# The last attention by pairs of heads over two PSUM banks, with its value products four heads at a time

**Profile.** How to read it: one execution, slowest core, us unless ns; L and a number is a source line. 1 busy time by engine, 2 the same in 40 slices (tenths; PEclk the granted TensorE clock), 3 DMA queues, 4 the chain that set the end, 5 groups by cost and what they waited for, 6 DMA issues and landing times. The chain is left out here.

```text
span 713.9 us, 13692 instructions; the slowest of 8 cores (698.0 to 713.9 us)
## 1 busy us (share of the span) xinstructions
PE 611.1 (86%) x5368; PEld 421.8 (59%) x5368; DVE 449.4 (63%) x1056; ACT 295.3 (41%) x614; POOL 224.4 (31%) x198
## 2 busy tenths in 40 slices
PE   3799999979978989898779987699886887998887
PEld 2676767748756868778635556455544444444444
DVE  5686658726664443443868634667654589788965
ACT  1276566622544334330223323133225566657631
POOL 2323062002021111110323420133324378697550
PEclk9899999979999999988979999789988779899999
DMA  7800000001000000000000000000001433333101
GB/s 179 274 5 2 2 2 2 2 0 46 0 3 2 1 2 2 2 1 2 0 1 0 1 0 1 0 1 0 1 1 32 126 100 111 98 90 101 55 1 30
DMA packets 16223, 22.88 MB, mean 32 GB/s; under 512 B 1776, under 2 KB 12400, under 8 KB 16032
## 3 DMA queue, kind: packets, MB, share of 16 engines
q1 hardware_dynamic: 14320, 21.09, 10.1%
q10 hardware_dynamic: 1840, 0.92, 0.4%
HBM read 18.33 MB, written 3.67 MB: 31 GB/s over the span
## 5 line engine op out<-in xcount | busy, mean ns | idle before, releaser
L2493 POOL TENSOR_TENSOR att_w_fix<-att_miss,att_w 128x512 f32<-128x512 f32 x48 | 65.7, 1383 | 29.0 <-DVE att_w L2450 29.0
L1759 ACT ACTIVATE att_prob<-bank,att_low 128x256 f32<-128x256 f32 x128 | 50.4, 477 | 14.5 <-DVE att_low L1609 11.6
L1609 DVE TENSOR_REDUCE att_low<-bank 128x4 f32<-128x1024 f32 x32 | 39.2, 1224 | 23.8 <-PE bank L1848 23.8
L2169 PE MATMUL bank<-att_q_rows,att_k_rows 72*128 72x256 bf16 x256 | 40.1, 289 | 15.8 <-DVE att_miss L2439 9.8
L2771 POOL TENSOR_TENSOR att_moved<-att_masked,att_low 128x392 f32<-128x392 f32 x16 | 13.5, 841 | 108.4 <-DVE att_low L2702 108.4
L2169 PEld LDWEIGHTS bank<-att_q_rows,att_k_rows 72*128 72x128 bf16 x256 | 22.3, 101 | 37.3 <-issue 14.5
L2911 PE MATMUL bank<-fold_vo,att_aT 128*128 128x128 f32 x256 | 36.8, 313 | 7.6 <-issue 4.4
L2911 PEld LDWEIGHTS bank<-fold_vo,att_aT 128*128 128x128 f32 x256 | 35.6, 227 | 9.9 <-issue 8.3
L1842 PE MATMUL bank<-att_k,att_q_heads 64*64 64x256 f32 x512 | 40.2, 389 | 1.4 <-DVE att_q_steps L1567 0.7
L2136 ACT ACTIVATE att_inv<-bank 128x512 f32<-128x512 f32 x64 | 34.8, 599 | 14.1 <-PE bank L2169 14.1
L2307 ACT ACTIVATE att_th<-bank 128x512 f32<-128x512 f32 x24 | 14.3, 598 | 60.8 <-PE bank L2378 53.9
(11 more groups left out here) (416 smaller groups left out, 1419.7 us busy)
## 6 DMA issues: line engine op xcount, KB each, us to landing
att_q_rows<-parts_dram SPq DMA_DIRECT2D x48, 96.0 KB
att_k_rows<-parts_dram SPq DMA_DIRECT2D x48, 96.0 KB
parts_dram<-att_parts SPq DMA_DIRECT2D x7, 384.0 KB, 2.6
wqkv<-in_L_attn_w_qkv_dram SPq DMA_DIRECT2D x1, 1536.0 KB, 11.2
const<-in_const_dram SPq DMA_DIRECT2D x1, 588.0 KB, 5.4
wd<-in_L_ffn_Wd_dram SPq DMA_DIRECT2D x1, 576.0 KB, 7.6
ffn_raw_int<-in_ffn_w_dram SPq DMA_DIRECT2D x1, 576.0 KB, 4.5
x_all<-in_L_attn_x_dram ACTq DMA_DIRECT2D x2, 256.0 KB, 5.1
```

The costliest lines, as they stand in the source:

```text
L1609: dve.tensor_reduce(low[:, u % 2, :], unit_b[u % 2].rearrange("p half two c -> p (half two) c"), AX.X, ALU.max, negate=True).then_inc(low_ ...
L1759: last = act.activation(prob[:, u % 2, two, half, :], unit_b[u % 2][:, half, two, :], ACT.Exp, bias=low[:, u % 2, 2 * half + two:2 * half ...
L2169: last = pe.matmul(banks[e][:, j * S:(j + 1) * S], k_rows[:, kind, 2 * p + e, j * P:(j + 1) * P], q_rows[:, kind, 2 * p + e, :], start=Tru ...
L2493: pool.tensor_tensor(flat(w_fix[:, place % 4]), miss[:, n % 4, :], flat(w[:, n % 6]), ALU.mult).then_inc(w_pool.sem, 1)
```

**Old kernel.**

| what | before |
|---|---|
| time, median of 3 runs | 716.47 us (712.53 to 734.13) |
| profiled execution, its own time | 715.78 us |
| span of its slowest core (core 7) | 713.9 us |
| spans of the 8 cores | 698.0 to 713.9 us |
| busy in the span: TensorE, VectorE, ScalarE, GpSimd | 86%, 63%, 41%, 31% |
| granted TensorE clock, core 7, mean | 0.922 |

**Computes.**

```python
def _L3_attn_ref(x, w_qkv, b_qkv, w_out, b_out):
    H = 16                       # hd = 8, N = 256
    ...
    q = jax.nn.elu(q) + 1
    k = jax.nn.elu(k) + 1
    rot_q = apply_rope(q)
    rot_k = apply_rope(k)
    attn_num = jnp.einsum('bhid,bhjd->bhij', rot_q, rot_k)
    attn_denom = jnp.einsum('bhid,bhjd->bhij', q, k)
    attn_weights = attn_num / attn_denom
    out = jnp.einsum('bhij,bhjd->bhid', attn_weights, v)
    ...
x = x + _L3_attn_ref(_layernorm(x, axis=-1), ...)
x = x + 0.5 * _L3_ffn_ref(_layernorm(x, axis=-1), ...)
```

**Modification.** Two heads of a step now share one tile of two adjoining banks (1024 columns): two such tiles for denominators, one for numerators. Each ScalarE, VectorE and GpSimd instruction of a step covers both heads at once. GpSimd makes the correction of all heads and VectorE none. The value products wait for two steps and then run over four heads, one in each band, all rough terms in one call and all corrections in another. TensorE's order in a step is now denominators two steps ahead, rough value terms, numerators one step ahead, correction terms. Three buffers of the stage before the attention (th, share, hid) now lie in the attention's own.

```diff
@@ att3: buffers @@
-        inv = sb(pre + "inv", [P, 4, N * S])
-        miss = sb(pre + "miss", [P, 4, N * S])
-        w = sb(pre + "w", [P, 6, N, S])
-        w_fix = sb(pre + "w_fix", [P, 4, N, S])
+        inv = sb(pre + "inv", [P, 3, 2 * N * S])
+        miss = sb(pre + "miss", [P, 3, 2 * N * S])
+        w = sb(pre + "w", [P, 4, 2 * N * S])
+        w_fix = sb(pre + "w_fix", [P, 4, 2 * N * S])
...
+        den_b, num_b = [g["psum"][:, 1024 * (1 + n):1024 * (2 + n)] for n in range(2)], g["psum"][:, 1024 * 3:1024 * 4]
...
+        th = miss[:, 0, :].rearrange("p (b c) -> p b c", b=2)
+        share = w_fix[:, 0, :].rearrange("p (b c) -> p b c", b=2)
+        hid = w[:, 0:2, :].rearrange("p a (b c) -> p (a b) c", b=2)
@@ inverses (ScalarE), products and denominators (TensorE) @@
-                if n >= 4:
-                    act.wait_ge(roughed.sem, n - 3)
-                act.activation(inv[:, n % 4, :], den_b[n % DEN][:, :], ACT.Ln).then_inc(logged.sem, 1)
-            for e in range(2):
-                n = t * HEADS + 2 * p + e
-                act.wait_ge(logged.sem, n + 1)
-                act.activation(inv[:, n % 4, :], inv[:, n % 4, :], ACT.Exp, scale=-1.0).then_inc(inverted.sem, 1)
+            n = t * PAIRS + p
+            if n >= 3:
+                act.wait_ge(roughed.sem, n - 2)
+            act.activation(inv[:, n % 3, :], den_b[n % 2], ACT.Ln).then_inc(logged.sem, 1)
+            act.wait_ge(logged.sem, n + 1)
+            act.activation(inv[:, n % 3, :], inv[:, n % 3, :], ACT.Exp, scale=-1.0).then_inc(inverted.sem, 1)
...
-        def products(pe, t, p, kind, banks, done):
+        def products(pe, t, p, kind, dst, done):
             for e in range(2):
                 for j in range(N):
-                    last = pe.matmul(banks[e][:, j * S:(j + 1) * S], k_rows[:, kind, 2 * p + e, j * P:(j + 1) * P],
+                    last = pe.matmul(dst[:, (2 * e + j) * S:(2 * e + j + 1) * S], k_rows[:, kind, 2 * p + e, j * P:(j + 1) * P],
                                      q_rows[:, kind, 2 * p + e, :], start=True, stop=True)
             last.then_inc(done.sem, 1)
...
             if n >= 2:
-                pe.wait_ge(missed.sem, 2 * (n - 1))
-            products(pe, t, p, 0, [den_b[(2 * n + e) % DEN] for e in range(2)], den_ps)
+                pe.wait_ge(missed.sem, n - 1)
+            products(pe, t, p, 0, den_b[n % 2], den_ps)
@@ VectorE: after @@
+                def misses(n):
+                    dve.wait_ge(inverted.sem, n + 1)
+                    if n >= 3:
+                        dve.wait_ge(w_pool.sem, n - 2)
+                    dve.scalar_tensor_tensor(out=miss[:, n % 3, :], in0=den_b[n % 2], scalar=-0.5, in1=inv[:, n % 3, :],
+                                             op0=ALU.mult, op1=ALU.mult).then_inc(missed.sem, 1)
+
+                def weights(n):
+                    dve.wait_ge(num_ps.sem, n + 1)
+                    if n >= 4:
+                        dve.wait_ge(w_pool.sem, n - 3)
+                        dve.wait_ge(first_used.sem, (n - 4) // 2 + 1)
+                    dve.scalar_tensor_tensor(out=w[:, n % 4, :], in0=num_b, scalar=-2.0, in1=inv[:, n % 3, :],
+                                             op0=ALU.mult, op1=ALU.mult).then_inc(roughed.sem, 1)
+
+                        n = t * PAIRS + p
+                        misses(n)
+                        weights(n)
@@ VectorE: before @@
-                        for e in range(2):
...
-                            if in_two(n):
-                                dve.scalar_tensor_tensor(out=miss[:, n % 4, :], in0=den_b[n % DEN][:, :], scalar=-0.5, in1=inv[:, n % 4, :],
-                                                         op0=ALU.mult, op1=ALU.mult).then_inc(missed.sem, 1)
-                            else:
-                                dve.tensor_tensor(miss[:, n % 4, :], den_b[n % DEN][:, :], inv[:, n % 4, :], ALU.mult).then_inc(missed.sem, 1)
...
-                            if in_two(n):
-                                dve.scalar_tensor_tensor(out=flat(w[:, n % 6]), in0=num_b[e][:, :], scalar=-2.0, in1=inv[:, n % 4, :],
-                                                         op0=ALU.mult, op1=ALU.mult).then_inc(roughed.sem, 1)
-                            else:
-                                dve.tensor_tensor(flat(w[:, n % 6]), num_b[e][:, :], inv[:, n % 4, :], ALU.mult).then_inc(roughed.sem, 1)
-                        n = t * HEADS + 2 * p
-                        if not in_two(n):
-                            dve.wait_ge(roughed.sem, n + 1)
-                            dve.scalar_tensor_tensor(out=flat(w[:, n % 6]), in0=miss[:, n % 4, :], scalar=2.0, in1=flat(w[:, n % 6]),
-                                                     op0=ALU.subtract, op1=ALU.mult).then_inc(w_dve.sem, 1)
@@ GpSimd @@
-                        for e in range(2):
-                            n = t * HEADS + 2 * p + e
-                            if not in_two(n):
-                                continue
-                            place = by_pool(n)
-                            pool.wait_ge(roughed.sem, n + 1)
-                            if place >= 4:
-
-                                back = n - 5 if in_two(n - 5) and by_pool(n - 5) == place - 4 else n - 6
-                                pool.wait_ge(w_used.sem, back // 2 + 1)
-                            pool.tensor_tensor(flat(w_fix[:, place % 4]), miss[:, n % 4, :], flat(w[:, n % 6]), ALU.mult).then_inc(w_pool.sem, 1)
+                        n = t * PAIRS + p
+                        pool.wait_ge(roughed.sem, n + 1)
+                        if n >= 4:
+                            pool.wait_ge(second_used.sem, (n - 4) // 2 + 1)
+                        pool.tensor_tensor(w_fix[:, n % 4, :], miss[:, n % 3, :], w[:, n % 4, :], ALU.mult).then_inc(w_pool.sem, 1)
@@ TensorE: value products @@
-                def values(t, p):
-                    n = t * PAIRS + p
-                    pe.wait_ge(roughed.sem, 2 * n + 2)
-                    pe.wait_ge(w_dve.sem, n // 2 + 1)
-                    if p == 0:
+                def value_product(t, m, grp, j, src, **flags):
+                    at = grp * MEMBERS * VCOL + 32 * m
+                    return pe.matmul(o_b[32 * grp:32 * grp + 32, 0:S], v[:, t % 2, j, at:at + 32], src, **flags)
+
+                def first_terms(four):
+
+                    t, m = four // MEMBERS, four % MEMBERS
+                    pe.wait_ge(roughed.sem, 2 * four + 2)
+                    if m == 0:
                         pe.wait_ge(s["v_ready"].sem, s["v_ready"].at(t, 1))
                         if t >= 1:
                             pe.wait_ge(s["oT_ready"].sem, s["oT_ready"].at(t - 1, 1))
-
-                    for term in range(2):
-                        for j in range(N):
-                            for e in range(2):
-                                if term == 1 and not in_two(2 * n + e):
-                                    continue
-                                if term == 1 and j == 0 and e == (0 if in_two(2 * n) else 1):
-                                    pe.wait_ge(w_pool.sem, by_pool(2 * n + 2))
-                                grp, m = head(p, e)
-                                at = grp * MEMBERS * VCOL + 32 * m
-                                src = w_fix[:, by_pool(2 * n + e) % 4, j, :] if term == 1 else w[:, (2 * n + e) % 6, j, :]
-                                last = pe.matmul(o_b[32 * grp:32 * grp + 32, 0:S], v[:, t % 2, j, at:at + 32], src,
-                                                 start=(m == 0 and j == 0 and term == 0),
-                                                 stop=(m == MEMBERS - 1 and j == N - 1 and (term == 1 or not in_two(2 * n + e))))
-                    last.then_inc(w_used.sem, 1)
+                    for j in range(N):
+                        for grp in range(GROUPS):
+                            pair, e = 2 * four + grp // 2, grp % 2
+                            last = value_product(t, m, grp, j, w[:, pair % 4, (2 * e + j) * S:(2 * e + j + 1) * S],
+                                                 start=(m == 0 and j == 0), stop=False)
+                    last.then_inc(first_used.sem, 1)
+
+                def second_terms(four):
+
+                    t, m = four // MEMBERS, four % MEMBERS
+                    pe.wait_ge(w_pool.sem, 2 * four + 2)
+                    for j in range(N):
+                        for grp in range(GROUPS):
+                            pair, e = 2 * four + grp // 2, grp % 2
+                            last = value_product(t, m, grp, j, w_fix[:, pair % 4, (2 * e + j) * S:(2 * e + j + 1) * S],
+                                                 start=False, stop=(m == MEMBERS - 1 and j == N - 1))
+                    last.then_inc(second_used.sem, 1)
@@ TensorE: order of one turn @@
                 def turn(t, nxt):
                     for p in range(PAIRS):
-                        numerators(t, p)
-                        if p >= 2:
```

(67 more changed lines are left out.)

**Forecast.** GpSimd, at about 103 us, was taken to bound the attention; with waits and a slightly longer tail the stage takes 110 us instead of 121. Nothing outside changes, so 716.5 becomes 705 us, range 694 to 716.

**Effect.** New time over old: 1.048, so slower.

| what | before | after |
|---|---|---|
| time, median | 716.47 us | 746.3 us |
| profiled execution, its own time | 715.78 us | 746.3 us |
| span of the slowest core (core 7 in both) | 713.9 us | 744.4 us |
| median span of each half of the cores | 703.9, 700.3 us | 729.4, 734.0 us |
| last attention on core 7, first rough weights to last correction product | 568.7 to about 689.5 us | 569.2 to about 720 us |

The ratio after to before is 1.048 (95% interval 1.043 to 1.053). Some executions of every kernel here are slowed by a disturbance that lowers one die's clock; ratios and the times of the experiments leave them out, which gives 742.5, 743.0 and 746.3 us for the kernel after and, beside the experiments, 708.6 to 716.0 us for the kernel before. The layers ahead of the attention end where they ended; the 30 us lie between 569 and 720 us.

A forecast was written before the change was run, and what follows sets the result against it.

The forecast's parts named there:

- The busy time of each engine was summed: Attention stage: VectorE about 83 us, TensorE about 70, GpSimd about 103 and the limit; stage 110 us instead of 121.
- two of four turns shorter by 4 to 5 us: Attention: GpSimd's preparation fills the first two turns, so only the last two become shorter, by 4 to 5 us each.
- TensorE falls to about 70 us: Attention's value products: four bands do four heads in nearly the same time, some 35 us instead of 71.
- VectorE falls from 105 to 83 us: Attention: 64 passes over 1024 columns at 1.22 us, 78 us, replace 128 over 512 and 16 for corrections, some 100 us.
- GpSimd needs 2.4 us for 1024 columns: GpSimd's attention passes: 32 at about 2.4 us make 77 us instead of 65.7, raising GpSimd to about 103 us.
- The forecast's own way to a slower time: Attention: late GpSimd splitting delays ScalarE and TensorE, passes take 2.8 us; stage 123 us, kernel 719; no separate chance given.

**Why the prediction was wrong.**

The forecast was 705 us, 11 less than before; the kernel took 746.3, 30 more. The main cause of the loss is TensorE's new order. With the order of before put back and everything else kept as changed, the kernel took 724.4 to 725.3 us instead of 742.5 to 746.3, some 20 of the 30 us, at a granted clock that was still low (0.75 in the stage, 0.70 with the new order). The second cause is TensorE's lower clock: with the old order and 56 more f32 matmuls, two in most steps, into columns that nobody reads, the clock rose to 0.87 and more and the kernel took 710.5 and 715.9 us, 9 to 15 us less, which is the time of the kernel before. Even then nothing of the forecast gain showed: VectorE still waited 31 us for inverses, outputs, swap and numerators, against 13 before.

- *The busy time of each engine was summed, and the fullest taken as the limit: GpSimd with 103 us, stage 110 us.* This is the step that failed. (By its own terms, two of four turns shorter by 4 to 5 us, the sum gives 111 to 113 us; that slip is small.) GpSimd did have 100.4 us of work, close to the forecast, but the stage took about 151 us, with GpSimd idle 48 us, mostly for rough weights. The waits of the four engines for each other, for which the sum had no term but a few us, set the time. In the new order TensorE issues the numerators of the next step, which need VectorE's last result of this step, and the correction terms, and only behind them the once-a-turn products (output, projection, swap) that VectorE and ScalarE wait for. ScalarE stood 4.16 us before one projection, while TensorE did the next numerators, a call of correction terms and the projection itself (1.0, 1.9 and 2.1 us, at the lower clock); it took the next inverses only then, and VectorE waited 6.03 us for them. In all, VectorE's waits for inverses, outputs, swap and numerators rose from 13 to 51 us. Moving the once-a-turn work ahead of the next numerators (and of the correction terms behind them) gave 728.7 to 735.3 us, in the middle 12 us less. Moving the rough value terms behind the numerators gave nothing, 743.1 and 747.3 us.
- *TensorE falls to about 70 us.* A call of value products over four heads takes 1.07 us at the full clock, and 32 of them would be the 35 us forecast. They took 51.2 us and TensorE was busy for 110 us, because the granted clock fell from 0.92 to 0.70 of full on the slowest core: much of the stage ran at the lower of its two levels, 1.2 GHz, where the same call took 1.94 us. It fell after TensorE had been less busy: in one case 1.4 of 5 us, after which the next 5 us were granted 0.57, in another 1.0 of 5 us, after which they were granted 0.50. That relief alone does this was shown on the kernel before: without half of its value products the clock fell from 0.98 to 0.74 and the kernel took 1.010 of its time (1.004 to 1.015). The Trainium skill, in "TensorE: Matmul & The Clock Gate", section "HAM oscillation — how this bites in real kernels", describes a matmul kernel whose waits, there for DMA, let the clock fall again and again. The trace agrees, with waits for other engines in their place: stretches of 5 us granted 1.00 are followed by the two just named, and the mean of the stage is 0.70.
- *The clock by itself is not the main cause.* Under the new order 60 such added matmuls raised it from 0.70 to 0.86 and the kernel still took 740.6 us, 2 to 6 us less, with the same VectorE waits of 50 us in all. The added matmuls are themselves 25 to 26 us of TensorE work at the full clock (an estimate from the 0.44 us between the start of one and that of the next work), so under either order the higher clock alone may be worth more than what was gained; that was not measured.
- *VectorE falls from 105 to 83 us.* It measured 96.8. The pass of 1024 columns cost 1.216 us as expected, but two adjoining passes of 512 columns had cost 1.28 us together, not twice 0.68: the records overlap, and the sum of mean durations counted the overlap as work. Widening saves 0.06 us a pair, some 4 us, beside the 13.3 us of corrections that left VectorE. And some 7 us came back: six groups of small VectorE operations on SBUF tiles took 17.5 us instead of 10.6, and one of them is seen below to be held by a GpSimd pass.
- *GpSimd needs 2.4 us for 1024 columns.* Right: 2.36 us, 75.5 us in all. The forecast's own way to a slower time, GpSimd late with the splitting and passes of 2.8 us, is not what happened: ScalarE's wait for the last part that GpSimd splits off fell from 14.0 to 4.1 us on core 0.

What of the 20 us is due to each part of the order is settled only so far: about 12 us by the once-a-turn work. The rest may go with the place of the correction terms, since ScalarE's wait for the last of a turn (21.2 us in 4 waits) shrank to the one at the end (8.1 us) only with the full old order, and stayed (21.0 us) when only the once-a-turn work was moved; the place of the correction terms was not tried by itself.

**What to carry to other kernels.**

Where several engines pass work round in a loop, sum the loop as well as each engine: for each product at which another engine waits, ask what stands ahead of it in the issuing queue, and whether that can start yet. A product that waits for the step's last result belongs behind everything that is ready and that others need, once-a-turn work above all. And relief for TensorE is worth little where it only opens gaps: price the stage at the lower clock as well, and read the granted clock of the stage after.

**What the runs showed of the hardware.**

- Added matmuls, 56 of them and by that estimate 25 us at the full clock, made a kernel 9 to 15 us faster (724.4 and 725.3 to 710.5 and 715.9), with the granted clock of the stage up from 0.75 to 0.87 and more. Half of the value products taken away made another 1.0% slower (0.4 to 1.5%), with the clock down from 0.98 to 0.74.
- The order of the bands within a call did not matter: 16 records over four bands took 1.07 us with all four in turn and 1.08 us with two bands first and the other two afterwards, as much as 8 records over two bands took before (1.06 us). Read from these, products on other bands seem to start without waiting for busy bands to end; this was not measured by itself.
- A long GpSimd pass can hold a tiny VectorE operation for its whole length. A VectorE operation over 128x2 elements with both inputs in SBUF, 0.15 us before, took 2.32 us beside the wider pass (start and length, VectorE's and then GpSimd's, core 7 after):

```profile
611.56 2.32 DVE L329 SCALAR_TENSOR_TENSOR att_mean<-att_apart,att_stats 128x2 f32<-128x2 f32 x1
```

```profile
611.51 2.35 POOL L2459 TENSOR_TENSOR att_w_fix<-att_miss,att_w 128x1024 f32<-128x1024 f32 x1
```

  The two end together, at 613.88 and 613.86 us, while VectorE's 1024-column passes, with one input in PSUM, took 1.21 to 1.23 us with or without GpSimd at work. The Trainium skill, in "SBUF — State Buffer", section "Who interferes with whom", says that a VectorE instruction with two SBUF inputs contends with a GpSimd instruction that reads SBUF, and calls the port pair that they share an exclusive lock. The trace agrees, with 2.32 us against 0.15, GpSimd having started 0.05 us earlier.
